# Attention with routed experts: projections of batches 1 to 3 moved from between the first row maxima to the gating stretch, and the last window's quotients moved ahead of additions

## What was changed

The nine projections of batches 1 to 3 become one run of matmuls behind the first 16 items (with the two small rank sums inside it, ahead of batch 2's V), on fixed banks; ScalarE alone takes Q, K and V out of PSUM, and GpSimd adds V's bias to batches 1 to 3 in windows 4, 13 and 20. Batch 3's Q and K rows get buffers of their own, and GpSimd splits batches 1, 2 and 3 later; eight of its row placements move from before window 0 to window 4. At the end the last batch's XP is made in window 28 and not behind all others' work, GpSimd and not SyncE issues the loads of the last sums and of the second results, VectorE makes `other_quotients` and the reciprocal of window 30's sums ahead of the additions, and the last reciprocals ahead of the first half's layer norm. In the diff, lines without a role here are left out.

```diff
...
-        SPLIT_IN = {6: 2, 10: 3}
+        SPLIT_IN = {8: 2, 17: 3}
...
-        A, BB, C, DD = 0, 2, 4, 6
+        A, BB, C = 0, 2, 4
         TURN_BANKS = (A, C, A, C)
-        Q_BANKS, K_BANKS, V_BANKS = (C, C, C, C), (A, C, C, DD), (BB, C, C, C)
+        Q_BANK, K_BANK, V_BANK = C, A, BB
         GATE_AT, SUMS_AT = 0, TILES * E
...
+            def q_rows(b):
+                return work[:, 4, :] if b == LAST else q32[:, b % 2, :]
+            def k_rows(b):
+                return angles[:] if b == LAST else k32[:, b % 2, :]
...
                     sp.dma_start(per_expert[:, :, B2_AT:WC], b2_rows[:].unsqueeze(1).to_broadcast([E, P, D])).then_inc(experts_in, 16)
+                    load_max(0)
                     store_parts(1)
-                    load_max(0)
                     load_max(1)
...
                         store_sums(w - 1)
-                        load_blocks(w + 2 - FFN_FIRST)
+                        if w + 2 > FFN_FIRST:
+                            load_blocks(w + 2 - FFN_FIRST)
                         if w == NW - 2:
                             sp.wait_ge(y_placed, SLOT_BLOCKS * 16)
                             sp.wait_ge(xpb_ready, B)
-                            load_results(0)
+                            load_results(sp, 0)
                         load_max(w + 1)
+                        if w + 2 == FFN_FIRST:
+                            load_blocks(0)
                         if w == 1:
...
-                    sp.wait_ge(sums_stored, (NW - NC) * (U * 16) + CREDIT_SUMS)
-                    sp.wait_ge(outT_ready, B - 1)
-                    for m, dst in ((1, denom), (0, numer)):
-                        sp.dma_start(dst[0:LATE_ROWS], attn_sums[m, B - 1, 0:LATE_ROWS]).then_inc(sums_in, 16)
-                    sp.wait_ge(v_staged, NU * STEPS)
-                    load_results(1)
                     for b in range(LAST):
...
-                    def project_q(b, c):
-                        if c == 0:
-                            pe.wait_ge(xpT_ready, b + 1)
-                            if b == 1:
-                                pe.wait_ge(xnT_ready, B)
-                            if b >= 2:
-                                pe.wait_ge(v_read, b)
-                        last = mm(bank[:, Q_BANKS[b] + c, :], wq[:], xpT(b)[:, c * CH:(c + 1) * CH], start=True, stop=True)
-                        if c == NC - 1:
-                            last.then_inc(q_ready, 1)
-                    def project_k(b, c):
-                        if c == 0:
-                            if b == 1:
-                                pe.wait_ge(q_read, 3)
-                            if b == 2:
-                                pe.wait_ge(q_read, 5)
-                            if b == 3:
-                                pe.wait_ge(slots_ready, 1)
-                                pe.wait_ge(b2_ready, 1)
-                        last = mm(bank[:, K_BANKS[b] + c, :], wk[:], xpT(b)[:, c * CH:(c + 1) * CH], start=True, stop=True)
-                        if c == NC - 1:
-                            last.then_inc(k_ready, 1)
-                    def project_v(b, c):
-                        if c == 0:
-                            if b == 0:
-                                pe.wait_ge(peT_ready, 1)
-                            if b == 1:
-                                pe.wait_ge(k_read, 3)
-                            if b == 2:
-                                pe.wait_ge(k_read, 5)
-                            if b == 3:
-                                pe.wait_ge(q_read, 6)
-                        for t in range(c * HT, (c + 1) * HT):
-                            last = mm(two_banks(V_BANKS[b])[:, t * P:(t + 1) * P], xpT(b)[:, t * P:(t + 1) * P], wv[:],
+                    def project_q(b):
+                        pe.wait_ge(xpT_ready, b + 1)
+                        if b == 1:
+                            pe.wait_ge(xnT_ready, B)
+                        if b >= 2:
+                            pe.wait_ge(q_read, b + 1)
+                        for c in range(NC):
+                            last = mm(bank[:, Q_BANK + c, :], wq[:], xpT(b)[:, c * CH:(c + 1) * CH], start=True, stop=True)
+                        last.then_inc(q_ready, 1)
+                    def project_k(b):
+                        if b == 1:
+                            pe.wait_ge(item_read, ITEMS + CREDIT_ITEM)
+                        if b >= 2:
+                            pe.wait_ge(k_read, b + 1)
+                        for c in range(NC):
+                            last = mm(bank[:, K_BANK + c, :], wk[:], xpT(b)[:, c * CH:(c + 1) * CH], start=True, stop=True)
+                        last.then_inc(k_ready, 1)
+                    def project_v(b):
+                        if b == 0:
+                            pe.wait_ge(peT_ready, 1)
+                        if b >= 2:
+                            pe.wait_ge(v_read, b)
+                        for t in range(NT):
+                            last = mm(two_banks(V_BANK)[:, t * P:(t + 1) * P], xpT(b)[:, t * P:(t + 1) * P], wv[:],
                                       start=True, stop=True)
-                        if c == NC - 1:
-                            last.then_inc(v_ready, 1)
+                        last.then_inc(v_ready, 1)
...
                             turned(bank[0:E, 7, 0:D], b2_in[:], ident[:]).then_inc(b2_turned, 1)
-                        project_beside(1, i - FIRST_AT)
-                    for i in range(2):
-                        max_item(i, 1, 1)
-                    for n in range(2 * NC):
-                        project_beside(2, n)
-                    pe.wait_ge(ranks_counted, 1)
-                    mm(bank[:, 6, SUMS_AT:SUMS_AT + E], below[:], prefix[1][:, PAD + TILES - 1, :], start=True, stop=True)
-                    mm(bank[:, 6, SUMS_AT + E:SUMS_AT + 2 * E], ones[:], prefix[1][:, PAD + TILES - 1, :], start=True,
-                       stop=True).then_inc(ranks_summed, 1)
-                    for n in range(2 * NC, 3 * NC):
-                        project_beside(2, n)
+                    for b in range(1, B):
+                        project_q(b)
+                        project_k(b)
+                        if b == 2:
+                            pe.wait_ge(ranks_counted, 1)
+                            mm(bank[:, 6, SUMS_AT:SUMS_AT + E], below[:], prefix[1][:, PAD + TILES - 1, :], start=True, stop=True)
+                            mm(bank[:, 6, SUMS_AT + E:SUMS_AT + 2 * E], ones[:], prefix[1][:, PAD + TILES - 1, :], start=True,
+                               stop=True).then_inc(ranks_summed, 1)
+                        project_v(b)
                     pe.wait_ge(ones_in, 2 * 16)
                     assert LEAD == 2
-                    for i in range(2, ITEMS):
+                    pe.wait_ge(k_read, B + 1)
+                    for i in range(ITEMS):
+                        if i == 1:
+                            pe.wait_ge(v_read, B)
                         max_item(i, 1, 1, turned=5)
                         if i == 3:
                             turn_max(0, 4)
-                        project_beside(3, i - LAST_AT)
-                    pe.wait_ge(k_read, 2 + B)
-                    pe.wait_ge(v_read, B)
                     for w in range(2 * RING + 1):
...
                             project_others(0)
+                        if t == 5:
                             move_shares(0, slice(0, CH), 1)
-                        if t == 6:
+                        if t == 7:
                             project_last(0, 1)
...
                     nc.scalar.copy(b2_rows[:], bank[0:E, 7, 0:D]).then_inc(b2_ready, 1)
-                    take_q(1)
-                    first_q(1)
-                    take_k(1)
-                    first_k(1)
-                    second_q(1)
-                    second_k(1)
                     act.wait_ge(prob_in, 1)
                     nc.scalar.activation(gate(2), gate(1), ACT.Exp).then_inc(prob_exp, 1)
+                    def take_v(b):
+                        act.wait_ge(v_ready, b + 1)
+                        nc.scalar.copy(batch_of(V, b).rearrange("p t d -> p (t d)"), two_banks(V_BANK)).then_inc(v_read, 1)
+                    for b in range(1, B):
+                        if b == 2:
+                            act.wait_ge(q_parts, 1)
+                        if b == LAST:
+                            act.wait_ge(xpT_ready, B)
+                        take_q(b)
+                        if b == 2:
+                            act.wait_ge(k_parts, 1)
+                        take_k(b)
+                        take_v(b)
+                    first_q(1)
+                    first_k(1)
...
-                    act.wait_ge(q_parts, 1)
-                    take_q(2)
-                    act.wait_ge(k_parts, 1)
-                    take_k(2)
                     assert LEAD == 2
                     take_turned(0)
-                    act.wait_ge(q_parts, 2)
-                    take_q(3)
```

(115 more changed lines are left out.)

## What the kernel has to compute

```python
x = L0_attn_x                                  # 4 x 1024 x 128, f32
xn = layernorm(x)
# attention: 16 heads of 8 channels
xp = xn + positions                            # sine and cosine, one table for all batches
Q, K, V = (xp @ W.T + b for each of Wq, Wk, Wv)
attn = softmax(Q K^T / scale * scale_matrix)   # per batch and head, 1024 x 1024
a = layernorm(xp + (attn @ V) @ Wo.T + bo) * gamma_rby + beta
# experts: 8, hidden width 512, the best 2 of each token
probs = softmax(xn @ gate_w + gate_b); mask = top 2 of probs
f = sum over e of mask_e * (relu(xn @ w1[e] + b1[e]) @ w2[e] + b2[e])
out = x + a + f
```

## The kernel as it stood

| | |
|---|---|
| median of 3 runs | 940.48 us (938.29 to 943.01) |
| the profiled execution | 942.13 us, span 940.3 us |
| busy share | PE 90%, DVE 78%, ACT 73%, POOL 46% |
| chain that ended last | PE 47%, ACT 21%, issue 10%, POOL 10%, DVE 9% |
| granted TensorE clock, mean | 0.931 |

### Profiler output for the unedited kernel

The page is one execution under the profiler, slowest core; times in us unless marked ns, Lnnn a source line. Parts: engine busy times, 40 slices in busy tenths (PEclk is TensorE's granted clock), DMA queues, the critical chain, the costliest instruction groups (busy, mean ns, idle before and its releaser), DMA issues.

```text
span 940.3 us, 16349 instructions
## 1 busy us (share of the span) xinstructions
PE 847.4 (90%) x5643; PEld 321.5 (34%) x5643; DVE 735.6 (78%) x862; ACT 685.9 (73%) x1487; POOL 429.4 (46%) x653
## 2 busy tenths in 40 slices
PE   1697689999989999999999999999999999999883
PEld 1442221111133434443433443433443433343221
DVE  7847768999967789787777798787777897877285
ACT  2322027888878888888888888888888887888861
POOL 0042445668453746446543535445624436354301
PEclk9755559999999999999999999999999999999986
DMA  5377402221145353624242534234342624121460
GB/s 122 100 238 181 111 22 74 75 78 53 44 133 158 99 177 102 187 70 140 93 137 80 163 103 124 84 101 128 98 135 67 193 75 127 52 86 63 110 182 23
DMA packets 71584, 103.18 MB, mean 110 GB/s; under 512 B 12735, under 2 KB 47711, under 8 KB 71503
## 3 DMA queue, kind: packets, MB, share of 16 engines
q1 hardware_dynamic: 54436, 49.57, 18.6%
q0 software_dynamic: 14720, 51.57, 18.0%
q10 hardware_dynamic: 2346, 1.00, 0.5%
HBM read 75.03 MB, written 30.76 MB: 113 GB/s over the span
## 4 chain that ended last, share of the span: by engine, by line
PE 47%; ACT 21%; issue 10%; POOL 10%; DVE 9%; DMA 1%; SPq 1%; ACTq 0%; POOLq 0%; DVEq 0%
PE bank L772 12%; PE bank L726 12%; ACT shared L1139 12%; PE bank L797 8%; ACT shared L1120 7%; PE bank L809 5%; POOL slot_rows L1651 5%; PE bank L761 2%; DVE row_max L1325 2%; PE bank L674 1%; PE bank L688 1%; PE bank L663 1%; PE bank L704 1%; PE bank L655 1%; DVE work L1494 1%
## 5 line engine op out<-in xcount | busy, mean ns | idle before, releaser
L1325 DVE TENSOR_REDUCE row_max<-bank 128x1 f32<-128x1024 f32 x512 | 615.8, 1220 | 161.1 <-PE bank L726 156.9
L1139 ACT ACTIVATE shared<-bank 128x512 f32<-128x512 f32 x1024 | 541.7, 611 | 109.1 <-PE bank L761 104.0
L726 PE MATMUL bank<-KS,QS 48*128 48x512 bf16 x1024 | 313.4, 397 | 25.1 <-DVE row_max L1325 15.2
L761 PE MATMUL bank<-QS,KS 51*128 51x512 bf16 x1024 | 320.0, 387 | 8.3 <-DMA QS<-max_parts 1.1
L772 PE MATMUL bank<-shared,VS 128*32 128x512 f32 x2048 | 275.2, 610 | 1.2 <-ACT shared L1139 1.1
L726 PEld LDWEIGHTS bank<-KS,QS 48*128 48x128 bf16 x1024 | 60.3, 95 | 300.0 <-issue 152.3
L1634 POOL COPY VS<-V 128x32 f32<-128x32 f32 x128 | 25.1, 210 | 206.8 <-PE bank L772 206.5
L761 PEld LDWEIGHTS bank<-QS,KS 51*128 51x128 bf16 x1024 | 70.9, 93 | 82.2 <-ACT shared L1139 64.5
L1664 POOL DMA_INDIRECT shared<-weight_rows,weight_row x72 | 69.5, 965 | 53.7 <-DMA shared<-weight_rows,weight_row 40.2
L1120 ACT ACTIVATE shared<-bank,shared 128x128 f32<-128x128 f32 x288 | 82.4, 368 | 13.9 <-PE bank L797 13.9
L1676 POOL DMA_INDIRECT y_rows<-shared x72 | 73.2, 1017 | 32.5 <-POOL shared L1673 18.9
(11 more groups left out here) (220 smaller groups left out, 504.8 us busy)
## 6 DMA issues: line engine op xcount, KB each, us to landing
slot_rows<-shared SPq DMA_DIRECT2D x1, 4644.0 KB, 15.6
shared<-slot_rows SPq DMA_DIRECT2D x24, 193.5 KB
attn_sums<-sums SPq DMA_DIRECT2D x120, 32.0 KB
q_parts_rows<-parts SPq DMA_DIRECT2D x24, 128.0 KB, 2.9
k_parts_rows<-parts SPq DMA_DIRECT2D x12, 256.0 KB, 3.9
KS<-k_parts_rows SPq DMA_DIRECT2D x32, 96.0 KB
QS<-max_parts SPq DMA_DIRECT2D x192, 2.0 KB
work<-attn_sums SPq DMA_DIRECT2D x6, 512.0 KB, 4.6
```

The lines of the kernel that those rows point to most:

```text
L726: last = mm(bank[:, 2 * (i % 2) + c, :], QS[rows, q:q + P], KS[rows, k:k + CH], start=True, stop=True)
L761: mm(logits_bank(t, u, wide, steps), KS[rows, k:k + P], QS[rows, q:q + CH], start=True, stop=True).then_inc(tile_ready, 1)
L1139: nc.scalar.activation(probs[:, t % 2, u, :], logits_bank(t, u, wide, steps), ACT.Exp).then_inc(tile_out, 1)
L1325: v_.tensor_reduce(row_max[:, half, n:n + 1], two_banks(2 * (i % 2)), AX_X, ALU.max).then_inc(item_read, 1)
```

## A guess before measuring

Two stretches were taken to count: the start, where windows wait for VectorE to reduce 32 items, and the end, where ScalarE idles inside the last window. Sum: 940.5 - 12 - 5 - 1 = 922 us, range 914 to 930.

## Measured

Faster: a run takes 1.6% less time than it did.

| | before | after |
|---|---|---|
| median | 940.57 us (4 runs, 938.29 to 943.01) | 926.35 us (4 runs, 922.41 to 927.25) |
| ratio to before | | 0.9835, 95% interval 0.9808 to 0.9862 |
| span of the profiled execution | 940.3 us | 925.2 us |
| granted clock, mean | 0.931 | 0.942 |
| busy us: PE, DVE, ACT, POOL | 847.4, 735.6, 685.9, 429.4 | 832.4, 734.2, 688.9, 441.4 |

The change gains 14.2 us (1.5% by the medians, 1.65% by the ratio). GpSimd is busy 12 us more, VectorE and ScalarE nearly as long as before; the time is won and lost in waits and in TensorE's clock. Medians and ratios leave out one execution in a slower state: 2455 us, one of seven of the kernel before that stand beside the first three experiments.

A forecast was written before the change was run, and what follows sets the result against it.

The forecast's parts named there:

- Half projections between items cost VectorE 1.8 us each: Start, first block: six of 16 items freed at 1.78 us each, so the block ends at about 72 us.
- Nine projections at half clock, 34 us, so the second block from 105 us: Start, between the blocks: nine projections of at most 3.75 us in a row; second block starts at about 105 us.
- the start's term: Start, 32 items: second block's maxima negated at 124 us in place of 136.07, 12 us gained, all on the path.
- the 0 to 4 us allowed for a clock that rises sooner: TensorE's clock: denser work may lift it sooner, worth 0 to 4 us.
- The routing ends before the projections do: Start: the routing runs on VectorE under the nine projections and should end first; no separate size given.
- its rank sums, held until batch 2's K is projected, would wait for K: Start: the routing should end before the projections even with its rank sums held for batch 2's K; no size given.
- GpSimd's later splits and bias additions fit into idle time, 0 to 3 us: Windows: this GpSimd work fits into idle time; priced, with the later load of the second maxima, at 0 to 3 us.
- An earlier load of the last maxima, 1 us gained: End: perhaps 1 us from loading the last maxima sooner, since the load ahead no longer waits for XP.
- Quotients early, 4 us: Last window: ScalarE idles 7.43 us behind quotients, a reciprocal and the move of shares; about 4 us of it goes.
- the last reciprocals early, 4 us, against 4 us of normalisation behind them: End: last reciprocals start 4 us sooner after their sums; the first half's normalisation, then behind them, costs about 4 us.
- the 1 us net for the clock and GpSimd's later work: Whole kernel: the last 1 us subtracted in the sum, beside clock worth 0 to 4 and GpSimd's work costing 0 to 3.
- The rival: First window: half clock kept through it, up to 20 us more, about 943 us; slower by over 0.5% had chance 0.04.

The follow-up runs named there:

- the first three experiments: Against the changed kernel: V's load held until the last maxima landed, 918.6 us; last maxima issued ahead of XN, 916.06 us; start alone with the old end, 920.57 us.

## Review

### Why the direction was right, and two terms were not

The main cause of the measured gain is the start, where the projections of batches 1 to 3 no longer stand between the items whose row maxima VectorE takes. With the start alone and the old end the kernel took 920.57 us, 19.8 us under the kernel before that was run beside it; the whole change gains 14.2 us. In the profile of the changed kernel the second block of row maxima ends at 116.51 us in place of 136.07.

**Half projections between items cost VectorE 1.8 us each: right.** The first block was to end at 72 us; it ended at 72.7. TensorE needed 1.03 us for an item's two matmuls and 2.07 for the half projection behind it, so items came every 2.97 us; alone they come every 1.18, VectorE's own time.

**Nine projections at half clock, 34 us, so the second block from 105 us: wrong, the step that made the start's term too small.** They took 24.2 us and the block began at 96.1 us, since the clock rose to full inside the run: Q of batch 1 took 3.46 us, K 1.88. It fell back where TensorE stopped for 2.80 us for the ranks and then made their sums, four matmuls of 8 columns (V of batch 2, right behind them, took 3.76 us, batch 3's 1.95). The start so gave 19.6 us where 12 were forecast, more than the 0 to 4 us allowed for a clock that rises sooner would cover. The price of a projection was read from a stretch at half clock and carried over to an arrangement that sets its own clock. With TensorE held back until the ranks were there, so that nothing broke the run, the nine took 18.1 us, all but the first at full clock. The Trainium skill, "TensorE: Matmul & The Clock Gate", section "What's actually happening", says that the clock depends on how busy the array has been of late. The runs with the nine projections in a row agree with it. The kernel before does not: there TensorE was busy 12.00 of 12 us (112 to 124 us) at half clock.

**The routing ends before the projections do: right; its rank sums, held until batch 2's K is projected, would wait for K: wrong.** The routing ended at 92.0 us, the projections at 95.5. At half clock batch 2's K would have ended near 90 us, after the ranks; at full clock it was done 2.80 us before the rank sums could begin, TensorE stood still, and the clock fell. The kernel with TensorE held back for the ranks had no such stop and nine projections 6.1 us shorter.

**GpSimd's later splits and bias additions fit into idle time, 0 to 3 us: right.** GpSimd is 12 us busier, and the windows up to the last took 756.4 us against 755.9.

**An earlier load of the last maxima, 1 us gained: wrong in sign, 10.1 us lost.** The forecast looked at what the load waits for (XP, made earlier now) and not at what shares the DMA engines with it. GpSimd issues 2.8 MB (the last sums, and the second of the experts' two results, into V) right behind SyncE's 2 MB of the first results, into XN, and the six transfers of 2 KB that bring the maxima are issued behind XN by SyncE. They were first issued at 866.53 us, and the last window's first logits waited for them until 883.87 us, 11.17 us of idle TensorE; before, with the same 2 MB of XN ahead of them and the sums and V behind, the wait was 1.11 us. Two experiments changed it: with V's load held back until the maxima were in, the wait was 4.27 us and the kernel took 918.6 us; with the maxima issued ahead of XN, and so 4.2 us sooner, there was no such wait and the kernel took 916.06 us. With the whole end as before and only the start changed, the wait was 1.57 us. So the loads moved to GpSimd make the wait, V's for the most part. Whether they hold the maxima directly or by slowing XN ahead of them stays open. The Trainium skill, "DMA: Bandwidth & Descriptors", section "Issuing engines are not separate DMA queues", says that DMAs started by different engines run on the same DMA engines and interleave. The traces agree: XN's slowest transfer took 18.3 us to land with the sums and V beside it, 11.0 us with the sums alone, and 7.1 us in the kernel before, with neither. After the wait the clock was low too: the first products took 1.93 us each where 1.06 is usual.

**Quotients early, 4 us, and the last reciprocals early, 4 us, against 4 us of normalisation behind them: right in kind, 2 us too small in sum.** ScalarE's pause inside the last window fell from 7.43 to 0.98 us; the last reciprocals start 0.5 us after the copy of their sums begins, 4.7 before (924.28 against 919.58); from the addition of XP to the second half until the end it is 12.5 us, 8.8 before. From the last window's first logits the end came 6.1 us sooner, even with the clock low at first.

The median lay 4 us above the forecast of 922 (its terms add up to 922.5). That it came so near is in part luck, because the errors went opposite ways: the start gained 7.6 us more than forecast, while the end, forecast to gain 5 us, lost 4.0 (10.1 lost, 6.1 gained), and the 1 us net for the clock and GpSimd's later work did not come (the windows up to the last lost 0.5). The rival, a half clock kept through the first window by the long run of projections, did not come. The clock did fall again at about 98 us, among the items, and was full from about 125.5 us, 9 us into the first window; in the kernel before it rose at about 145 us, also 9 us into that window.

### What to carry to other kernels

In this kernel, matmuls of full size that held up another engine's short work were better put in a run of their own beneath that engine's chain. Their time is best bounded at both clock levels before it is summed, and the run is best checked for a stop inside it: the nine projections took 24.2 us with one and 18.1 without. Here the rank sums might be asked for one projection later, so that the run starts early and does not break; that was not tried. When loads are moved to another issuing engine to start sooner, list what is in flight at that time: a transfer of kilobytes that gates a window is better issued ahead of megabytes that only an addition at the end wants (no wait here, against 11.17 us).

### What the runs showed of the hardware

A fully busy TensorE did not always bring the full clock. In the kernel before, half projections of f32 alternate with items of bf16 without a gap for 12 us at half clock; in the changed kernel f32 projections in a row run at full clock. First before, then after, stretches with busy us of PE, PEld, DVE, ACT, POOL and the granted clock:

```profile
112.00:124.00 12.00, 12.00 (x24) 3.89 (x24) 4.90 (x4) 2.32 (x2) 9.78 (x9) 0.50 0.13 42
```

```profile
76.00:80.00 4.00, 4.00 (x23) 2.81 (x22) 3.69 (x10) 2.58 (x3) 0.00 (x0) 1.00 0.65 171
84.00:88.00 4.00, 3.50 (x16) 3.50 (x17) 2.46 (x12) 0.00 (x0) 0.00 (x0) 0.57 0.61 140
```

The two arrangements differ in what is between the projections (matmuls with 48 rows of weights and bf16 data before, none after). Why the clock stays at its lower level (1.2 GHz) in the one and reaches the upper (2.4 GHz) in the other was not tried by itself and stays open.
